# A decoder block with token routing: order of the split products, shorter routing records, and the order of the last batch

## What was changed

- The products are ordered high parts first: for most products (`qk`, the embedding, the first and second FFN product, the projection) the two products with a high part of the data come first and the low part's product last, and each waits only for its own part. In the attention's output the block-diagonal product comes before the linear part for even chunks and behind it for odd ones. Several transposes move next to other fp32 products.
- The record that is scattered by rank has 258 floats in place of 514. The base row lies in its own buffer, and the FFN's result is added to the stored output by an accumulating scatter. `x2` no longer shares a buffer with the gate.
- In the last batch the projection comes directly behind the attention's output, ahead of the FFN work of sequence 14 and of the last two quarters of the second FFN product of sequence 13. The last two sequences have record buffers of their own, some splits go to GpSimd, and the last second FFN product runs by halves of the slots, each half scaled and scattered as it is done.
- ScalarE and VectorE queues are reordered to match; in the loop the load of the Gelu table moves from behind the first gated chunk to just ahead of the first Gelu.

```diff
--- before.py
+++ after.py
@@ -41,8 +41,8 @@
 TINY = 2.0 ** -126
 SCORE_SCALE = 2.0 ** 24
 SLOT_TILES = TOP // P
-WEIGHT, TOKEN = 2 * D, 2 * D + 1
-REC = 2 * D + 2
+WEIGHT, TOKEN = D, D + 1
+REC = D + 2
 
 
 
...
@@ -134,8 +133,13 @@
         v_split = gated = v_or_gated
         rec = sb("rec", [P, TILES, REC])
         y = rec[:, :, 0:D]
-        base = rec[:, :, D:2 * D]
-        sel = sb("sel", [P, SLOT_TILES, REC])
+        base = sb("base", [P, TILES, D])[:, :, :]
+        x2 = base
+        by_slot = sb("by_slot", [P, SLOT_TILES * (REC + D)])
+        sel = by_slot[:, 0:SLOT_TILES * REC].rearrange("p (k n) -> p k n", n=REC)
+        final = by_slot[:, SLOT_TILES * REC:].rearrange("p (k n) -> p k n", n=D)
+        late_records = [rows[:, SLOT_TILES * i:SLOT_TILES * (i + 1), 0:REC] for i in range(2)]
+        late_final = h[:, 0:SLOT_TILES, :]
         junk = sb("junk", [P, SEQ])
         junk8 = junk[:, :].bitcast(mybir.dt.uint8)
...
@@ -270,6 +275,15 @@
         def sel_loaded(eng, b):
             after_dma(eng, s_sel, b, 16)
 
+        def record(b):
+
+            if isinstance(b, int) and b >= BATCHES - 2:
+                return late_records[b - (BATCHES - 2)]
+            return sel
+
+        def result_rows(b):
+            return late_final if isinstance(b, int) and b == BATCHES - 1 else final
+
...
@@ -278,6 +292,13 @@
             eng.matmul(o, lhs[0], rhs[0], start=start, stop=False, skip_group_check=shared)
             eng.matmul(o, lhs[1], rhs[0], start=False, stop=False, skip_group_check=shared)
             return eng.matmul(o, lhs[0], rhs[1], start=False, stop=stop, skip_group_check=shared)
+
+        def mm2(eng, o, data, w, start, weights_left):
+
+            for i in range(2):
+                l, r = (w[i], data) if weights_left else (data, w[i])
+                m = eng.matmul(o, l, r, start=start and i == 0, stop=False, skip_group_check=True)
+            return m
 
...
             def load_selected(b):
                 waits = [(s_scattered, (b + 1) * 16 * TILES)]
-                if not (isinstance(b, int) and b == 0):
+                if isinstance(b, int) and b >= BATCHES - 2:
+                    waits += [(gathered[t], 16 * (BATCHES + 1)) for t in range(TILES)]
+                elif not (isinstance(b, int) and b == 0):
                     waits += [(sems["ys_ps"], b), (s_final_put, b * 16 * SLOT_TILES)]
                 apart(sp, *waits)
-                sp.dma_start(sel[:, :, :], by_rank[0:TOP, :].rearrange("(k p) n -> p k n", p=P)).then_inc(s_sel, 16)
-
+                sp.dma_start(record(b), by_rank[0:TOP, :].rearrange("(k p) n -> p k n", p=P)).then_inc(s_sel, 16)
+
+            load_selected(0)
             store_base(0)
-            load_selected(0)
-            with sp.Fori(1, BATCHES) as b:
+            with sp.Fori(1, BATCHES - 2) as b:
+                load_selected(b)
                 store_base(b)
-                load_selected(b)
+            load_selected(BATCHES - 2)
+            store_base(BATCHES - 2)
+            store_base(BATCHES - 1)
+            load_selected(BATCHES - 1)
             sp.wait_ge(s_stored, 16 * BATCHES)
             sp.wait_ge(s_final_put, 16 * SLOT_TILES * BATCHES)
...
@@ -422,7 +448,7 @@
                 done(pool.tensor_copy(rec[:, :, TOKEN].bitcast(I32), token_rows[:, bass.ds(b * TILES, TILES)]), "token")
 
             def scatter(b):
-                after_apart(pool, ("token", b, 0), ("weight", b, 0), ("base", b, TILES - 1), ("slot", b, 0))
+                after_apart(pool, ("token", b, 0), ("weight", b, 0), ("y", b, TILES - 1), ("slot", b, 0))
                 for t in range(TILES):
                     pool.indirect_dma_start(
...
-                        final[:, k, :], None,
-                    ).then_inc(s_final_put, 16)
+                    put_rows(b, k)
+
+            def put_rows(b, k):
+                pool.indirect_dma_start(
+                    out, bass.IndirectOffsetOnAxis(ap=record(b)[:, k, TOKEN:TOKEN + 1].bitcast(mybir.dt.uint32), axis=0),
+                    result_rows(b)[:, k, :], None, compute_op=ALU.add,
+                ).then_inc(s_final_put, 16)
+
+            def split_hidden(b, g):
+                after(pool, "hid_hi", b, g)
+                item(pool, "hid_lo", b, g - 1)
+                done(pool.tensor_tensor(hid[1][:, g, :], act[:, g % 2, :], f32(hid[0][:, g, :]), ALU.subtract), "hid_lo")
 
             gather(0)
...
@@ -473,11 +507,21 @@
             with pool.Fori(2, BATCHES - 1) as b:
                 step(b)
             step(BATCHES - 1, last=True)
+            split_hidden(BATCHES - 2, 0)
             root(2, BATCHES - 1)
             put_token(BATCHES - 1)
+            split_hidden(BATCHES - 2, 2)
+            pool.wait_ge(s_y_hi, 1)
+            pool.tensor_tensor(y_split[1], y, f32(y_split[0]), ALU.subtract).then_inc(s_y_lo, 1)
+            split_hidden(BATCHES - 2, 3)
+            put_final(BATCHES - 3)
             scatter(BATCHES - 1)
             put_final(BATCHES - 2)
-            put_final(BATCHES - 1)
+            stored(pool, BATCHES - 1)
+            sel_loaded(pool, BATCHES - 1)
+            for k in range(SLOT_TILES):
+                after(pool, "final", BATCHES - 1, k)
+                put_rows(BATCHES - 1, k)
 
 
...
-                    seed_ff(b - 1)
                 take_kv(b, 1)
+                if not first:
+                    make_base(b - 1)
                 if more:
                     take_h(b + 1, 0)
                     rows_hi(b + 1, 2)
-                seed_wo(b, 0)
+                if not first and not last:
+                    seed_ff(b - 1)
                 gated_hi(b, 0)
-                if not first:
-                    switch_table(ACT.Gelu_apprx_tanh)
-                gated_hi(b, 1)
                 if more:
                     rows_hi(b + 1, 3)
+                seed_wo(b, 0)
+                gated_hi(b, 1)
                 gated_hi(b, 2)
-                if not first:
+                if last:
+                    gated_hi(b, 3)
+                    seed_wo(b, 1)
+                    switch_table(ACT.Gelu_apprx_tanh)
                     take_ys(b - 1)
-                if more:
-                    take_h(b + 1, 1)
-                gated_hi(b, 3)
-                if last:
-                    seed_wo(b, 1)
-                    for g in range(FC // 2):
+                    for g in range(3):
                         gelu(b - 1, g)
                         hid_hi(b - 1, g)
+                    seed_ff(b - 1)
                     return
                 if not first:
+                    take_ys(b - 1)
+                seed_wo(b, 1)
+                take_h(b + 1, 1)
+                gated_hi(b, 3)
+                if not first:
+                    switch_table(ACT.Gelu_apprx_tanh)
                     gelu(b - 1, 0)
...
@@ -752,9 +795,14 @@
             after(sc, "y", BATCHES - 1)
             after(sc, "gate_ps", BATCHES - 1)
             sc.activation(y_split[0], y, ACT.Copy).then_inc(s_y_hi, 1)
+            gelu(BATCHES - 2, 3)
+            hid_hi(BATCHES - 2, 3)
             router_tanh(BATCHES - 1)
             make_base(BATCHES - 1)
-            seed_ff(BATCHES - 1)
+            after(sc, "prod", BATCHES - 1)
+            sc.activation(ps[:, 2, half(0)], b2_all[:, half(0)], ACT.Copy).then_inc(s_last_seed, 1)
+            after(sc, "t2", BATCHES - 1)
+            sc.activation(ps[:, 3, half(1)], b2_all[:, half(1)], ACT.Copy).then_inc(s_last_seed, 1)
             take_ys(BATCHES - 1)
...
@@ -867,8 +915,16 @@
                 sel_loaded(ve, b)
                 final_put(ve, b - 1)
                 for k in range(SLOT_TILES):
-                    done(ve.scalar_tensor_tensor(final[:, k, :], ps[:, 6, half(k)], sel[:, k, WEIGHT:WEIGHT + 1],
-                                                 sel[:, k, D:2 * D], ALU.mult, ALU.add), "final")
+                    done(ve.tensor_scalar(final[:, k, :], ps[:, 6, half(k)], record(b)[:, k, WEIGHT:WEIGHT + 1], None,
+                                          ALU.mult), "final")
+
+            def last_result(b):
+                sel_loaded(ve, b)
+                after(ve, "h_plus", b)
+                for k in range(SLOT_TILES):
+                    ve.wait_ge(s_last_ff2, k + 1)
+                    done(ve.tensor_scalar(late_final[:, k, :], ps[:, 2 + k, half(k)],
+                                          record(b)[:, k, WEIGHT:WEIGHT + 1], None, ALU.mult), "final")
 
...
             def tail2_x(b, p):
                 after(ve, "rstd1", b)
                 after(ve, "h_plus", b)
+                if p == 0:
+                    stored(ve, b - 1)
                 for t in (2 * p, 2 * p + 1):
...
                 if more:
...
-                    split_hidden(b - 1, 0)
-                    tail2(b, 0)
-                    tail2(b, 1)
+                    take_ys(b - 1)
+                    tail2_x(b, 0)
+                    tail2_x(b, 1)
+                    tail2_h(b, 0)
+                    tail2_h(b, 1)
```

(233 more changed lines are left out.)

98 lines of the change are left out of this document (41 added, 57 removed).

## What the kernel has to compute

```python
h = tok_ref(x, tables, projections)                  # (16, 512, 256), times sqrt(256)
u = layernorm(layernorm(h))                          # attention's own norm has weights
qk = silu(u @ Wqk.T + bqk); v = silu(u @ Wv.T + bv); gate = silu(u @ Wg.T + bg)
qq, lq, qkk, lk = rope(qk * gamma + beta)
quad = relu(qq @ qkk.T / 64 + bias) ** 2 @ v         # inside groups of 64
lin = lq @ (lk.T @ v / 512)                          # over the whole sequence
h = h + layernorm(gate * (quad + lin) @ Wo.T + bo)
y = layernorm(h)
scores = y @ w_router
top_scores, top_idx = top_k(scores, 256)
w = sigmoid(top_scores)
processed = gelu(y[top_idx] @ W1 + b1) @ W2 + b2
out = h + y; out[top_idx] += w * processed
```

## The kernel as it stood

| | |
|---|---|
| median of 3 runs | 814.82 us |
| profiled execution | 818.63 us, span 816.8 us |
| PE busy | 768.8 us (94%) |
| DVE / ACT / POOL busy | 590.8 us (72%) / 609.6 us (75%) / 289.7 us (35%) |
| 138 to 186 us: PE busy, granted clock | 47.58 of 48.00 us, 1.00 |
| 760 to 780 us: PE busy, granted clock | 16.15 of 20.00 us, 0.83 |
| 780 to 790 us: PE busy, granted clock | 5.92 of 10.00 us, 0.66 |
| 800 to 817 us: PE busy, granted clock | 7.03 of 17.00 us, 0.81 |

### One profiled run, no edit

The page is one execution under the profiler, slowest core; times in us unless marked ns, Lnnn a source line. Parts: engine busy times, 40 slices in busy tenths (PEclk is TensorE's granted clock), DMA queues, the critical chain, the costliest instruction groups (busy, mean ns, idle before and its releaser), DMA issues. The chain is left out here.

```text
span 816.8 us, 16521 instructions
## 1 busy us (share of the span) xinstructions
PE 768.8 (94%) x5214; PEld 692.0 (85%) x5214; DVE 590.8 (72%) x1558; ACT 609.6 (75%) x1128; POOL 289.7 (35%) x335
## 2 busy tenths in 40 slices
PE   7887999999999999999999999999999999999765
PEld 6577798998989898898989898898889899897765
DVE  4576769687786868777686968777686967777371
ACT  3664869787787978788786978788696978778242
POOL 2212415233341525334351524334251523434023
PEclk9798899999999999999999999999999999999888
DMA  5410211313120221213020122212021121312012
GB/s 178 165 53 8 81 52 47 105 35 116 32 92 26 73 77 47 103 34 116 24 99 28 50 100 47 103 34 93 30 82 61 47 103 34 116 29 97 26 40 91
DMA packets 25865, 56.60 MB, mean 69 GB/s; under 512 B 3891, under 2 KB 12659, under 8 KB 25844
## 3 DMA queue, kind: packets, MB, share of 16 engines
q0 software_dynamic: 9920, 32.88, 13.2%
q1 hardware_dynamic: 15924, 23.45, 8.7%
HBM read 26.86 MB, written 29.46 MB: 69 GB/s over the span
## 5 line engine op out<-in xcount | busy, mean ns | idle before, releaser
L404 POOL TENSOR_TENSOR rstd<-arg,neg_half 128x4 f32<-128x4 f32 x48 | 59.3, 1235 | 325.6 <-DVE arg L813 198.0
L427 POOL DMA_INDIRECT by_rank<-rec,slot x64 | 62.7, 980 | 66.4 <-ACT rec L535 40.3
L278 PE MATMUL ps<-ys_hi,w_hi 128*128 128x256 f32 x256 | 75.6, 295 | 10.1 <-DVE ys_lo L851 10.1
L586 ACT ACTIVATE act<-ps,early 128x256 f32<-128x256 f32 x128 | 53.0, 465 | 36.6 <-PE ps L280 31.6
L395 POOL DMA_INDIRECT rows<-in_table,ids_now x68 | 72.0, 1058 | 19.0 <-issue 18.2
L278 PE MATMUL ps<-w_o_hi,v_or_gated_hi 128*128 128x256 f32 x256 | 73.9, 289 | 2.7 <-issue 2.7
L1243 PE MATMUL ps<-w_hi,hid_hi 128*128 128x256 f32 x256 | 72.5, 283 | 3.8 <-DVE hid_lo L856 3.8
L280 PE MATMUL ps<-w_o_lo,v_or_gated_hi 128*128 128x256 f32 x256 | 74.0, 289 | 0.0
L279 PE MATMUL ps<-w_o_hi,v_or_gated_lo 128*128 128x256 f32 x256 | 74.0, 289 | 0.0
L1284 PEld LDWEIGHTS ps<-attnT,v 128*128 128x128 f32 x512 | 68.2, 194 | 5.5
L1243 PE MATMUL ps<-w_lo,hid_hi 128*128 128x256 f32 x256 | 72.2, 282 | 0.0
(11 more groups left out here) (176 smaller groups left out, 2642.1 us busy)
## 6 DMA issues: line engine op xcount, KB each, us to landing
sel<-by_rank SPq DMA_DIRECT2D x16, 514.0 KB, 3.7
out<-rec SPq DMA_DIRECT2D x16, 512.0 KB, 2.9
rec<-in_w_w SPq DMA_DIRECT2D x4, 512.0 KB, 7.5
rows<-in_table,ids_now POOLq DMA_INDIRECT x68, 3.8
by_rank<-rec,slot POOLq DMA_INDIRECT x64
late<-in_late SPq DMA_DIRECT2D x1, 640.0 KB
v<-in_w_v SPq DMA_DIRECT2D x1, 512.0 KB, 5.7
v<-in_w_g SPq DMA_DIRECT2D x1, 512.0 KB, 6.5
```

Source lines behind the costliest of these rows:

```text
L278: eng.matmul(o, lhs[0], rhs[0], start=start, stop=False, skip_group_check=shared)
L404: done(pool.tensor_tensor(rstd[i][:, :], arg[i][:, :], neg_half[:, :], ALU.pow), f"rstd{i}")
L427: pool.indirect_dma_start(by_rank, bass.IndirectOffsetOnAxis(ap=slot[:, t:t + 1].bitcast(mybir.dt.uint32), axis=0), rec[:, t, :], None,).t ...
L586: done(sc.activation(act[:, g % 2, TOP * (f % 2):TOP * (f % 2) + TOP], ps[:, 5 + 2 * (g % 2), half(f)], ACT.Gelu_apprx_tanh, bias=b_1[:, f ...
```

## Forecast, written ahead of the run

TensorE was taken to bound the loop and a chain of waits the part behind the last attention; 814.8 us less 11 us in the loop and 9 us in the tail gave 795 us, range 784 to 807 us.

## Measured

New time over old: 0.9675, so faster.

The changed kernel takes 788.95 us (median of 4 runs, 787.73 to 791.84), the kernel before 815.66 us beside it: ratio 0.9675, 95% interval [0.9639, 0.9711], 26.7 us less. The profiled execution has a span of 786.9 us; the one before had 816.8 us and was, with 818.63 us, 3 us above the median, so the two profiled spans lie 29.9 us apart.

The account below looks back on a forecast made before the run.

Parts of the forecast that it names:

- the gain from bringing fp32 work together: Loop: some five of about twelve returns from fp32 to split products in a step go, saving 0.4 us a step.
- the size of the gain in the last batch: Last batch: projection ends some 7 us earlier by moving ahead of FFN work, of which 6 us counted.
- what limits the end: End: the records' 3.73 us wait goes and TensorE's last FFN product, ending near 807 us before, becomes the limit.
- The second term: Loop: fewer returns from fp32 work to split products on TensorE, 0.4 us a step.
- The 0.08 us: Loop: claimed cost on TensorE of each return from fp32 work to split products, about 0.08 us.
- The first term: Loop: high products first cover TensorE's wait for the selected rows' low part, about 0.43 us a step.
- the deduction: Last batch: 6 us counted of some 7, as TensorE must still fit sequence 14's FFN ahead of the score row.
- 4 us less 1 us: End: own record buffers, scattering by halves and high parts first give about 4 us, less 1 us for the accumulating scatter.
- The rival: Loop: reordered ScalarE queue makes TensorE wait some 1.5 us in each of 13 steps, 826 us; chance of slower 0.06.

## Review

### Why the prediction was right, and where its steps missed

The forecast was 795 us with a range of 784 to 807; 788.95 us were measured. The direction and the range held. Three of its steps did not: the gain from bringing fp32 work together, the size of the gain in the last batch, and what limits the end. The 6 us that it missed lie, by the traces, in the last batch.

**The main cause.** The kernel is faster because TensorE waits less, in two places. By the two traces, 11.9 of 29.9 us come from the loop and 16.2 us from the last step and what follows it. In the loop the high products hide the split of the low parts: with the changed order but each high product waiting for the low part as well, the kernel took 813.33 us, and nearly the whole gain was lost. That is more than the loop had gained, since in the new order a second wait appears there, 0.58 us a step for the low part of the embedding's rows. In the last batch the projection no longer stands behind waiting FFN work: with that work put ahead of it again the kernel took 795.57 us, 6.6 us more.

**The loop: the sum held, by luck in part.** 0.83 us a step were forecast, 11 us; usual steps went from 46.3 to 45.5 us, and the loop of 13 steps from 603.3 to 591.4 us, of which 1.4 us is a single late load of records before. The forecast made it of 0.43 us for the wait for the selected rows' low part and 0.4 us for fewer returns from fp32 work to split products. One was too small and the other should have been nothing.

- The second term was wrong. With the fp32 transposes and block-diagonal products apart again, everything else as changed, a step took 45.4 us and the kernel 787.03 us: nothing lost. The 0.08 us was read from the rows rightly, but only on one side of the boundary. Four score transposes with a split product behind them hold TensorE 0.36 us and that product 0.32 us; with more fp32 work behind they hold it 0.44 us, and a split product inside its own run 0.24 us. Both make 0.68 us. What fewer returns save on split products, 0.41 us in a step, the fp32 products pay back with 0.51 us.
- The first term was too small. The wait was listed with 0.43 us, but from the product before it to the product behind it the trace before has 0.70 us where 0.12 is usual, and the next product is 0.19 us behind in place of 0.12: some 0.65 us a step. A listed wait is not the whole of what a wait costs here.
- Nor does the one wait give this alone. With only the first FFN product in the new order, the kernel before took 811.93 us, 4.6 us less, and 46.0 us a step, 0.33 us less: TensorE came to the projection earlier and waited there for its low part, with some 0.3 us and a late next product of 0.1 us. It is the same order in all the products behind one another that keeps the gain. The last 0.1 to 0.2 us a step is not settled.

**The last batch: right in kind, too small.** The projection was to end 7 us earlier, with 6 us counted since TensorE must fit the FFN ahead of the score row. Against its step it ended 13.3 us earlier (31.3 us in place of 44.6), and the deduction was not needed: TensorE waited 0.96 us for the scores. Stage by stage in the two traces the 13.3 us are:

- 7.5 us for the FFN work of sequence 14 and the waits for it, which stood between the attention's output and the projection. This is the term that the forecast had. Putting that work first again cost 6.9 us at the same place.
- 3.2 us up to the first product of the attention's output. Two quarters of sequence 13's second FFN product leave the last step, and the wait for the key-value product (1.83 us) gives way to one of 0.50 us. With the two quarters and the old order inside the attention's output put back, the projection ended 2.3 us later.
- 1.5 us in the attention's output (7.3 to 5.8 us) and 1.1 us in the projection (7.35 to 6.27 us), where the work is the same and the granted clock is not. Before, TensorE idled for 1.9 and 4.8 us, and the stretches behind were granted 0.77 and 0.70 of full speed, with products of the second one 0.21 us apart in place of 0.12, the lower of the two levels, 1.2 GHz. After, every stretch of the last step and the tail up to 778 us was granted 1.00. With that stretch's old order put back into the changed kernel, the attention's output was at full clock and took 6.0 us, 0.4 us of it a wait, against 7.3 us. For the projection no run isolates this part. The table of the profile before had shown 0.83 for 760 to 780 us, and the forecast gave it no price.

The Trainium skill has the rule on its page "TensorE: Matmul & The Clock Gate", section "Loop structure matters more than you think": "Whether your matmuls stay warm is determined by your loop nest". The traces agree: with the same products the attention's output and the projection were at 0.77 and 0.70 in one order and at 1.00 in the other.

**The end: the gain held, the limit only nearly.** 4 us less 1 us were forecast, on the ground that TensorE's last product takes over as the limit once the records have buffers of their own. From the weights of the last records to the end it went from 23.8 to 21.5 us, 2.3 us. The records still come last: the first half of the product is done at 775.2 us, and VectorE can scale it only at 776.58 us. But the margin is small. GpSimd starts the first half's scatter 0.79 us behind its result, and by the same 0.79 us the second half, which waits for TensorE, could start at 779.33 us, where it starts at 779.71. So, as an estimate, the records hold the end up by 0.4 us only.

With the last record load held back for the output scatter of sequence 14 again, the part from step 15 on took 76.3 us in place of 71.7 in the trace, while the whole time rose by 2.9 us, with intervals that overlap. So their own buffers are worth some 4.6 us by the trace, and two other things take about half of it back. An accumulating scatter holds GpSimd 1.55 us where a plain one held it 0.97, and the end lies 5.7 us behind the last issue in place of 5.0. And the scatter of the last records starts 1.6 us behind their weights in place of 0.8, since GpSimd still issues sequence 13's output ahead of it.

**The rival did not come.** The table load ahead of the first Gelu was feared to stall TensorE by 1.5 us a step; no wait of TensorE is listed in the loop. Its price of 826 us took the loop's gain away and added the whole stall of 20 us besides; a stall of 20 us against a gain of 11 would have given 815 us.

### What to carry to other kernels

Where a product is summed from high and low parts, issue the high products first in every product of the chain: done in one of them alone, here, half of the gain was lost at the next. Price a wait of the bounding engine from start to start of its neighbours, and in a tail that is a chain of waits add what the clock costs behind each idle stretch. Before grouping instructions to save a bubble, add up the starts over the whole boundary, with the last instruction of the group: a late second instruction can be an early first one.

### What the runs showed of the hardware that had not been expected

- A change from fp32 to split products cost TensorE nothing: fp32 products of 128 columns start 0.11 us apart, and four of them with the next split product take 0.68 us (0.36 + 0.32). With more fp32 work behind the four and the split product inside its own run it is 0.68 us too (0.44 + 0.24). A step took 45.4 us with 12 such changes and 45.5 us with 7.
- Idle time does not lower the clock alike each time: behind a gap of 1.9 us ahead of the attention's output the stretch was granted 0.77 before the change. With the order of that stretch brought back into the changed kernel, which had 1.1 us of waits there in two pieces, it was granted 1.00.
- An indirect scatter that adds to its target took GpSimd 1.55 us to issue in the last pair and 1.66 us as the median of 28 ahead of it. One that overwrites took 0.98 us as the median of 32, for the same 128 rows of 256 floats.
